# Feed-forward attention of a hybrid layer: score products on halves of the array's rows, and the last unit's maxima in the attention instead of among the experts

## The edit

The operands no longer fill 128 rows. Heads are laid out in pairs: an even head on rows 0 to 49 (48 products and 2 shift rows), an odd head on rows 64 to 113. A score matmul contracts 50 rows, a maximum's matmul 48. The two score matmuls of a pair are issued one behind the other, on different row halves and into different PSUM banks; they wait until both banks are free. Maxima are issued one by one; 16 in a row (one head) are on the same half. Of the keys there is one version instead of two, and the zeros and their fills are gone. A unit's operand load is 18 DMAs instead of 12, each query DMA half as large; a unit's shift load is 4 DMAs instead of 2.

The order in a step was: score pair, maxima, score pair, maxima, piece, values, maxima, maxima. It is now: score pair, maxima, maxima, score pair, maxima, piece, values, maxima. The maxima of the next batch's first unit are no longer made among the experts, but in the attention, whose plan then has 256 maxima in 64 steps instead of 192. The gap in the list of pieces is 4 steps instead of 12, and the sync engine's order of loads is changed.

```diff
-        q_op = fsb("q_op", [P, F_HEADS, T], BF16)
-        k_op = fsb("k_op", [P, 2, F_KV, T], BF16)
+        q_op = fsb("q_op", [P, F_HEADS // 2, T], BF16)
+        k_op = fsb("k_op", [P, F_KV, T], BF16)
...
-        REST = 12
+        REST = 4
...
-            pe.matmul(PS[:, first + n % number, :], q_op[:, REP * u + h, qt * P:(qt + 1) * P],
-                      k_op[:, 0, u, half * HALF:(half + 1) * HALF], start=True, stop=True).then_inc(F["mx"], 1)
+            pe.matmul(PS[:, MAX_AT + n % MAX_BANKS, :], q_op[rows, 2 * u + p, qt * P:(qt + 1) * P],
+                      k_op[rows, u, half * HALF:(half + 1) * HALF], start=True, stop=True).then_inc(F["mx"], 1)
...
-            units = F_KV if more and not tail else F_KV - 1
+            units = F_KV if more else F_KV - 1
...
-                due = quarter * AHEAD // 4 if quarter <= ahead else NM + int((quarter - ahead) * PACE / 4)
+                due = quarter * AHEAD // 4 + 1 if quarter < ahead else NM + 1 + (quarter - ahead) * PACE // 4
...
-                for h in heads:
-                    i = g * REP + h
-                    if i >= SCORE_BANKS:
-                        pe.wait_ge(F["p"], i - SCORE_BANKS + 1)
-                    pe.matmul(PS[:, i % SCORE_BANKS, :], k_op[:, 1, u, kt * P:(kt + 1) * P],
-                              q_op[:, REP * u + h, qh * HALF:(qh + 1) * HALF], start=True, stop=True).then_inc(F["sc"], 1)
+                i = g * REP + 2 * p
+                if i + 1 >= SCORE_BANKS:
+                    pe.wait_ge(F["p"], i + 2 - SCORE_BANKS)
+                for r in range(2):
+                    rows = slice(TILE * r, TILE * r + PRODUCTS + 2)
+                    pe.matmul(PS[:, (i + r) % SCORE_BANKS, :], k_op[rows, u, kt * P:(kt + 1) * P],
+                              q_op[rows, 2 * u + p, qh * HALF:(qh + 1) * HALF], start=True, stop=True).then_inc(F["sc"], 1)
...
-                for part in range(4):
-                    if part < 2:
-                        scores(g, range(2 * part, 2 * part + 2))
-                    elif part == 2 and g:
-                        values(g - 1)
...
+                scores(g, 0)
+                maxima(4 * g)
+                maxima(4 * g + 1)
+                scores(g, 1)
+                maxima(4 * g + 2)
+                if g < len(beside) and beside[g]:
+                    piece_tensor(pe, beside[g], tail, more)
+                if g:
+                    values(g - 1)
+                maxima(4 * g + 3)
...
-        def experts_tensor(pe, more):
-            def maximum(n):
...
-                maxima_tensor(pe, 0, F_KV - 1, n, BESIDE_AT)
+        def experts_tensor(pe):
...
-                    if piece == ("normed", 1):
-                        dve.memset(q_op[:, :, :], 0.0).then_inc(blank, 1)
```

More of the change, by code:

```diff
@@ L38 @@
 REP = F_HEADS // F_KV
-SHIFT = 64
+PRODUCTS, TILE = 48, 64
 EXPERTS, FF, CAPACITY = 8, 256, 1280
@@ L806, in program @@
         """.split()}
-        f_fills = [(k_op[0:SHIFT, :, :, :], 0.0), (k_op[SHIFT:, 0, :, :], 0.0), (k_op[SHIFT:, 1, :, :], 1.0),
+        f_fills = [(k_op[TILE - 32:TILE, :, :], 1.0), (k_op[2 * TILE - 32:, :, :], 1.0),
                    (v_aug[:, :, :, F_DIM + 1:], 0.0), (v_aug[:, :, :, F_DIM:F_DIM + 1], 1.0), (ones[:, :], 1.0),
                    (count[:, 0, :], 0.0)]
-        blank = signal("f_blank")
         weights_in = signal("f_weights_in")
@@ L1097, in parts_sync @@
             sp.wait_ge(F["pw"], 6 * 16)
-        SLOT_LOADS = 6 + 3 * 2
+        SLOT_LOADS = 2 * (6 + 3)
         ld = [signal(f"f_ld{u}") for u in range(F_KV)]
@@ L1106, in operands_sync @@
                 for qp in range(3 - kp):
-                    sp.dma_start(q_op[row:row + F_DIM, REP * u:REP * (u + 1), :],
-                                 q_dram[qp, REP * F_DIM * u:REP * F_DIM * (u + 1)].rearrange("(h d) n -> d h n", d=F_DIM)
-                                 ).then_inc(ld[u], 16)
+                    src_ = q_dram[qp, REP * F_DIM * u:REP * F_DIM * (u + 1)].rearrange("(p r d) n -> r d p n", r=2, d=F_DIM)
+                    for r in range(2):
+                        rows = slice(TILE * r + row, TILE * r + row + F_DIM)
+                        sp.dma_start(q_op[rows, 2 * u:2 * u + 2, :], src_[r]).then_inc(ld[u], 16)
                     row += F_DIM
-                rows = slice(row - F_DIM * (3 - kp), row)
                 part = k_dram[kp, F_DIM * u:F_DIM * (u + 1), :]
                 src_ = part[None, :, :].to_broadcast([3 - kp, F_DIM, T])
-                for ver in range(2):
-                    sp.dma_start(k_op[rows, ver, u, :], src_).then_inc(ld[u], 16)
+                for r in range(2):
+                    rows = slice(TILE * r + row - F_DIM * (3 - kp), TILE * r + row)
+                    sp.dma_start(k_op[rows, u, :], src_).then_inc(ld[u], 16)
         def operands_loaded(sp):
@@ L1125, in program, with maxima_tensor, shift_tensor, maxima_vector @@
         SCORE_BANKS, MAX_BANKS = 3, 3
[L1127 to L1131, removed]
+        MAX_AT = SCORE_BANKS
+        def maxima_tensor(pe, u, k, n):
             h, qt, half = n // (2 * NT), n // 2 % NT, n % 2
-            if at == MAXIMA_AT and i >= number or n >= number:
-                pe.wait_ge(F["mxd"], i - number + 1)
+            r, p = divmod(h, 2)
+            rows = slice(TILE * r, TILE * r + PRODUCTS)
+            if k or n >= MAX_BANKS:
+                pe.wait_ge(F["mxd"], k * NM + n + 1 - MAX_BANKS)
             if n == 0 and k:
                 pe.wait_ge(F["lo2"], k)
-            pe.matmul(PS[:, first + n % number, :], q_op[:, REP * u + h, qt * P:(qt + 1) * P],
-                      k_op[:, 0, u, half * HALF:(half + 1) * HALF], start=True, stop=True).then_inc(F["mx"], 1)
-        def shift_tensor(pe, k, at=MAXIMA_AT):
+            pe.matmul(PS[:, MAX_AT + n % MAX_BANKS, :], q_op[rows, 2 * u + p, qt * P:(qt + 1) * P],
+                      k_op[rows, u, half * HALF:(half + 1) * HALF], start=True, stop=True).then_inc(F["mx"], 1)
+        def shift_tensor(pe, k):
             pe.wait_ge(F["m"], k + 1)
-            pe.transpose(PS[0:REP * NT, at[0], 0:P], m_tok[:, :], ident[:, :]).then_inc(F["mt"], 1)
-        def maxima_vector(dve, k, n, at=MAXIMA_AT):
-            first, number = at
+            pe.transpose(PS[0:REP * NT, MAX_AT, 0:P], m_tok[:, :], ident[:, :]).then_inc(F["mt"], 1)
+        def maxima_vector(dve, k, n):
             dve.wait_ge(F["mx"], k * NM + n + 1)
@@ L1148, in maxima_vector, with shift_vector @@
                 dve.wait_ge(F["m"], k)
-            dve.tensor_reduce(mpart[:, n:n + 1], PS[:, first + n % number, :], AX, ALU.max).then_inc(F["mxd"], 1)
-        def shift_vector(dve, u, k, at=MAXIMA_AT):
+            dve.tensor_reduce(mpart[:, n:n + 1], PS[:, MAX_AT + n % MAX_BANKS, :], AX, ALU.max).then_inc(F["mxd"], 1)
+        def shift_vector(dve, u, k):
             dve.wait_ge(F["mxd"], (k + 1) * NM)
@@ L1158, in shift_vector @@
             dve.wait_ge(F["mt"], k + 1)
-            dve.tensor_scalar(sh[:, u, 0, :], PS[0:REP * NT, at[0], 0:P], -1.0, None, ALU.mult).then_inc(F["hi2"], 1)
+            dve.tensor_scalar(sh[:, u, 0, :], PS[0:REP * NT, MAX_AT, 0:P], -1.0, None, ALU.mult).then_inc(F["hi2"], 1)
             dve.wait_ge(F["hi2"], k + 1)
-            dve.scalar_tensor_tensor(sh[:, u, 1, :], PS[0:REP * NT, at[0], 0:P], -1.0, sh[:, u, 0, :], ALU.mult,
+            dve.scalar_tensor_tensor(sh[:, u, 1, :], PS[0:REP * NT, MAX_AT, 0:P], -1.0, sh[:, u, 0, :], ALU.mult,
                                      ALU.subtract).then_inc(F["lo2"], 1)
@@ L1166, in shift_sync, with maxima_plan @@
             for i in range(2):
-                sp.dma_start(q_op[SHIFT + i:SHIFT + i + 1, REP * u:REP * (u + 1), :].rearrange(
-                    "o h (j n) -> o (h j) n", n=P), sh[:, u, i, :]).then_inc(F["shl"], 16)
-        def maxima_plan(tail, more):
-            units = F_KV if more and not tail else F_KV - 1
+                for r in range(2):
+                    row = TILE * r + PRODUCTS + i
+                    sp.dma_start(q_op[row:row + 1, 2 * u:2 * u + 2, :].rearrange("o p (j n) -> o (p j) n", n=P),
+                                 sh[2 * NT * r:2 * NT * (r + 1), u, i, :]).then_inc(F["shl"], 16)
+        SHIFT_LOADS = 4
+        def maxima_plan(more):
+            units = F_KV if more else F_KV - 1
             plan, done, ahead = [], 0, NM * 4 // AHEAD
@@ L1182, in maxima_plan, with scores @@
                 plan.append(now)
+            assert done == NM * units and plan[-1] == []
             return plan
         def attention_tensor(pe, tail, more):
-            beside, plan = pieces_by_step(tail, more), maxima_plan(tail, more)
-            def scores(g, heads):
+            beside, plan = pieces_by_step(tail, more), maxima_plan(more)
+            def scores(g, p):
                 u, st = divmod(g, STEPS)
                 qh, kt = st // NT, st % NT
-                for h in heads:
-                    i = g * REP + h
-                    if i >= SCORE_BANKS:
```

(85 more changed lines are left out.)

## The program it belongs to

```python
def _gqa(x, qw, qb, kw, kb, vw, vb, ow, ob):        # 16 heads of 8, 4 key-value heads
    q = (x @ qw + qb).reshape(B, S, 16, 8).transpose(0, 2, 1, 3)
    k = (x @ kw + kb).reshape(B, S, 4, 8).transpose(0, 2, 1, 3)
    v = (x @ vw + vb).reshape(B, S, 4, 8).transpose(0, 2, 1, 3)
    k = jnp.repeat(k, 4, axis=1); v = jnp.repeat(v, 4, axis=1)
    attn = softmax(einsum('bhqd,bhkd->bhqk', q, k) / sqrt(8))
    return einsum('bhqk,bhkd->bhqd', attn, v).transpose(0, 2, 1, 3).reshape(B, S, 128) @ ow + ob
# then a norm, a gate with the top 2 of 8 experts (128 -> 256 -> 128, GELU), a norm and the residual
```

## Where the time went without the edit

| | |
|---|---|
| median of three runs | 4161.57 us |
| the profiled execution's span | 4158.0 us |
| TensorE matmuls busy | 3549.6 us (85%) |
| TensorE weight loads busy | 1968.6 us (47%) |
| VectorE busy | 2958.4 us (71%) |
| ScalarE busy | 1959.2 us (47%) |
| chain of waits that ended last, by engine | TensorE 67%, VectorE 18%, DMA 4%, ScalarE 4% |
| the same chain, by line | values L1205 11%, scores L1195 9%, maxima's matmuls L1137 9%, reductions L1149 4% |

### Its profile

How to read it: one execution, slowest core, us unless ns; L and a number is a source line. 1 busy time by engine, 2 the same in 40 slices (tenths; PEclk the granted TensorE clock), 3 DMA queues, 4 the chain that set the end, 5 groups by cost and what they waited for, 6 DMA issues and landing times.

```text
span 4158.0 us, 59306 instructions
## 1 busy us (share of the span) xinstructions
PE 3549.6 (85%) x20114; PEld 1968.6 (47%) x20306; DVE 2958.4 (71%) x8467; ACT 1959.2 (47%) x3734; POOL 730.8 (18%) x544
## 2 busy tenths in 40 slices
PE   5676675698998998987999999999698998999997
PEld 4565664122235234245677767777122225234245
DVE  5978978786848758724786867776786848858813
ACT  3333322276674665653333333333266673664652
POOL 3222222000000000000554545454100000000000
PEclk8777777699999999998999999999699999999998
DMA  2011010100010010000000000000200010010000
GB/s 59 1 31 23 8 31 27 33 22 13 1 33 2 1 33 1 1 1 32 1 1 1 1 1 1 1 1 3 58 21 13 1 33 2 1 33 1 1 1 21
DMA packets 63023, 57.56 MB, mean 14 GB/s; under 512 B 12480, under 2 KB 46592, under 8 KB 62720
## 3 DMA queue, kind: packets, MB, share of 16 engines
q1 hardware_dynamic: 62720, 53.77, 5.1%
HBM read 41.03 MB, written 12.19 MB: 13 GB/s over the span
## 4 chain that ended last, share of the span: by engine, by line
PE 67%; DVE 18%; DMA 4%; ACT 4%; issue 3%; SPq 2%; PEld 1%; PEldq 0%; another core or an unknown queue 0%; DVEq 0%; ACTq 0%; POOL 0%; POOLq 0%
PE ps L1205 11%; PE ps L1195 9%; PE ps L1137 9%; PE ps L1573 5%; PE ps L1308 5%; PE ps L1327 5%; PE ps L1601 5%; DVE mpart L1149 4%; DVE work L651 4%; DVE best L648 3%; PE ps L1587 2%; PE ps L1484 2%; DMA k_op<-k_dram 2%; ACT probs L1278 2%; PE ps L560 2%
## 5 line engine op out<-in xcount | busy, mean ns | idle before, releaser
L1149 DVE TENSOR_REDUCE mpart<-ps 128x1 f32<-128x512 f32 x2048 | 1282.8, 684 | 316.7 <-PE ps L1137 255.0
L1278 ACT ACTIVATE probs<-ps 128x512 f32<-128x512 f32 x2048 | 1059.8, 602 | 448.1 <-PE ps L1195 433.4
L1195 PE MATMUL ps<-q_op,k_op 128*128 128x512 bf16 x1980 | 653.8, 387 | 125.8 <-ACT probs L1278 51.8
L1137 PE MATMUL ps<-k_op,q_op 128*128 128x512 bf16 x1924 | 697.6, 401 | 73.4 <-DMA k_op<-k_dram 37.5
L1205 PE MATMUL ps<-probs,v_aug 128*32 128x512 f32 x4096 | 551.1, 610 | 2.3 <-ACT probs L1278 0.4
L1137 PEld LDWEIGHTS ps<-k_op,q_op 128*128 128x128 bf16 x2048 | 170.1, 98 | 626.9 <-DVE mpart L1149 437.5
L1195 PEld LDWEIGHTS ps<-q_op,k_op 128*128 128x128 bf16 x2048 | 191.8, 98 | 579.9 <-ACT probs L1278 364.5
L1629 ACT ACTIVATE c_p<-ps,c_shift 128x128 f32<-128x128 f32 (+7 forms) x256 | 190.4, 744 | 529.2 <-DVE c_shift L1673 529.2
L1719 POOL TENSOR_TENSOR c_p<-c_p,c_rec 128x128 f32<-128x128 f32 (+7 forms) x256 | 293.6, 1148 | 265.4 <-DVE c_rec L1680 264.7
L1371 DVE SCALAR_TENSOR_TENSOR src<-ps,wt,src 128x128 f32<-128x128 f32 x512 | 144.1, 344 | 260.3 <-PE ps L1327 260.3
L1601 PEld LDWEIGHTS ps<-c_pT,c_v 128*128 128x128 f32 x2304 | 286.4, 192 | 56.9 <-issue 49.0
(11 more groups left out here) (230 smaller groups left out, 4743.8 us busy)
## 6 DMA issues: line engine op xcount, KB each, us to landing
q_op<-q_dram SPq DMA_DIRECT2D x192, 64.0 KB
v_win<-v_dram SPq DMA_DIRECT2D x32, 320.0 KB, 7.3
q_dram<-q_part SPq DMA_DIRECT2D x24, 256.0 KB, 2.2
k_op<-k_dram SPq DMA_DIRECT2D x64, 48.0 KB
v_dram<-v_tok SPq DMA_DIRECT2D x4, 512.0 KB, 3.4
f_w<-in_L_ffn_w SPq DMA_DIRECT2D x2, 1024.0 KB
k_op<-k_dram SPq DMA_DIRECT2D x64, 32.0 KB
out<-x SPq DMA_DIRECT2D x1, 2048.0 KB, 8.7
```

The lines of the kernel that those rows point to most:

```text
L1137: pe.matmul(PS[:, first + n % number, :], q_op[:, REP * u + h, qt * P:(qt + 1) * P], k_op[:, 0, u, half * HALF:(half + 1) * HALF], start=T ...
L1149: dve.tensor_reduce(mpart[:, n:n + 1], PS[:, first + n % number, :], AX, ALU.max).then_inc(F["mxd"], 1)
L1195: pe.matmul(PS[:, i % SCORE_BANKS, :], k_op[:, 1, u, kt * P:(kt + 1) * P], q_op[:, REP * u + h, qh * HALF:(qh + 1) * HALF], start=True, st ...
L1278: act.activation(probs[:, g % 2, h, :], PS[:, i % SCORE_BANKS, :], ACT.Exp, scale=scale).then_inc(F["p"], 1)
```

## Timing with the edit

New time over old: 1.0636, so slower.

The changed kernel took 4437.53 us in the median of four executions (4401.0 to 4472.18); the kernel before took 4160.89. The ratio is 1.0636, 95% interval 1.0577 to 1.0694: slower by 6.4%, where 2.9% faster was forecast. The ratio leaves out the longest of the four, 4472.18 us, which counts as a slow run because it lies over 1.5% above the fastest.

What follows compares the result with a forecast made beforehand. TensorE was taken to bound the kernel in attention and experts. Steps with maxima (-86 us), batch starts (-10), experts (-54) and returning maxima (+27) summed to -123 us, about 4039; predicted 4040 us, range 3965 to 4115.

Steps and rivals of the forecast that it cites:

- Two score matmuls of a pair run at once: Attention steps with maxima: the pair's two score matmuls overlap on TensorE, so a step loses two of about 0.21 us, 0.42 us.
- A step with maxima falls from 3.04 to 2.7 or 2.75 us: Attention: 0.3 us less in each of 288 steps of both blocks, -86 us, with VectorE's four reductions (2.48 us) the next limit.
- The experts give 54 us: Four expert stages lose 64 maxima each at 0.21 us, 13.5 us a stage, as TensorE has no gap there: -54 us.
- The 256 maxima that come back in the attention cost 27 us: Attention: maxima taken from the experts return in four batches, 19 steps each, adding 0.3 to 0.4 us a step: +27 us.
- The strongest way to slower, 4200 us: Attention rival: no overlap or exposed weight loads, and bank waits starving ScalarE; 0.1 us more in 512 steps; slower given 0.06.

## Looking back

### Why the prediction was wrong

**The main cause is TensorE's clock, and the step that failed is the forecast's silence on it.** The forecast, 4040 us, was added up from steps read at nearly full clock (0.98 and 1.00 in the rows it rests on) and took for granted that the changed stretches would keep it; a slower clock stood in the sum at nothing. With maxima and scores both on half of the array's rows the mean granted clock fell from 0.921 to 0.798: 1150 us more of the span at 1.2 GHz, all in the changed stretches, where the clock fell from 0.98 to 0.74 and 0.72. A step takes 4.55 us at that clock and 2.64 at full, so a microsecond at half clock holds 0.42 us of loss. The four executions give a like factor: they took 4401.0, 4419.9, 4455.1 and 4472.2 us at mean clocks of 0.817, 0.812, 0.801 and 0.798; between the first and the last lie 196 us at half clock and 71 us of time, 0.36 each. With these factors the additional half clock costs 410 to 480 us, and without it the profiled execution of 4470 us would be at 3990 to 4060, 100 to 170 below before. The forecast lies in that range, but it is an estimate and no kernel here reached it.

**What shows that it is the rows.** In one layout, with order, loads and waits the same, only the maxima's rows were changed, the added ones meeting zeros in the keys. With maxima on 48 rows the kernel took 4421 and 4494 us at clocks of 0.821 and 0.804; with maxima on all 128 rows it took 4197 us at 0.909 to 0.915. With both on all rows, and the new order of the steps kept, it took 4192 us at 0.918, so the order isn't the cause. Half-row maxima with whole-row scores kept the clock too (0.908 in the kernel before, 0.907 in the changed one). Why the chip grants less to such a mixture isn't shown. The Trainium skill, in "TensorE: Matmul & The Clock Gate", section "HAM oscillation — how this bites in real kernels", ties a falling clock to waits in which TensorE idles. The trace agrees for 19 of 24 falls in the changed stretches, such as one at 859 us behind waits of 0.82 and 0.78 us; but then the clock stayed at half for 215 us with TensorE busy for 213.45 of them, and with the maxima alternating between the halves it stayed at full for 72 us in which TensorE idled for 18%. So idling isn't what kept it down.

**"Two score matmuls of a pair run at once": right.** Two take 0.39 us, one alone 0.38. The Trainium skill says the same of matmuls on distinct row groups in "TensorE: Matmul & The Clock Gate", section "The mechanism" (Part 3), and the trace agrees by those numbers.

**"A step with maxima falls from 3.04 to 2.7 or 2.75 us": right where the clock is full,** with 2.64, and the limit is the one that was named, VectorE's four reductions of 2.48 us. At half clock it is 4.55 us, with TensorE as the limit.

**"The experts give 54 us": right,** 55 measured (65.6 to 51.8 us a stage, four stages). It is 1.3% of the time, and it is hidden in the total.

**"The 256 maxima that come back in the attention cost 27 us": too little, as far as a run shows it.** With all rows whole, the full clock and the new order, the stretches from first to last score matmul took 2016 us against 2007 before, although their four expert stages are 55 us shorter. So something near 60 us was given back there. The new order of the step and more loads for each unit are in that figure; they weren't told apart.

**"The strongest way to slower, 4200 us: halves don't overlap, or ScalarE starves": wrong.** They overlap, and at full clock VectorE sets the step, not ScalarE. The rival that came true, a slower TensorE clock, was given no time and no chance, though the clock stood beside the rows that were read. Its price could have been worked out from them: values of 1.06 us and six times 0.21 us for four maxima and two pairs are 2.3 us of TensorE a step, doubled 4.6; measured were 4.55.

**What stays open.** The same step pattern ran at full clock around 1300 us and at half clock from 859 to 1074. Waits of TensorE stand ahead of most falls before and after the change; before, the clock came back within 3 to 10 us, here after 7 to 259. What brings it back, or fails to, wasn't isolated, nor why it fell five times without such a wait. Alternating the halves took away two thirds of the additional half-clock time between the shortest executions (972 us against 1610, 657 before) and less between the longest (1320 against 1806), at 4192 to 4315 us; why part of it stays isn't known.

### What to carry to other kernels

A change that leaves matmuls the same length but on fewer rows of the array can cost the clock, and the clock multiplies everything TensorE does there, the untouched matmuls too: here it turned a gain of 0.4 us a step into a loss of 1.5. Read the granted clock by stretch before and after, ahead of any other row, and price the lower level as a rival of its own. If only some matmuls go to halves, count the changes between half-row and whole-row matmuls as well: with score pairs on halves and maxima on all rows, at 0.11 us a change they took back all that the pairs gave (a step of 3.04 us, as with nothing paired).

### What the runs showed of the hardware that was not expected

- Long half clock with TensorE nearly never idle (213.45 of 215 us busy): 1582 to 1806 us at half clock with scores and maxima both on halves and 32 maxima in a row on one, 972 to 1320 with them alternating, 657 before, 688 to 809 where one or both kinds ran on all 128 rows.
- Behind waits of TensorE of 1.5 us in sum the clock fell in the kernel before as well as in the changed one; before it was back after 3 to 10 us, with every row whole in the changed order after 3 to 14, with scores and maxima on halves after up to 259.
- A change between a 48- or 50-row and a 128-row bf16 matmul puts the next one 0.32 us behind instead of 0.21, and its weights begin to load only when the one in flight is nearly through; among 128-row matmuls 0.21 us apart the loads are hidden. In an expert stage with 64 lone maxima this cost 13.5 us (79.1 against 65.6).
- A lone half-row maximum and one of the two scores behind it start together (1314.18 and 1314.19 us in the changed kernel), so overlap comes also without being arranged.
- The kernels that fell to half clock scatter: 4401 to 4472 us, and 4192 to 4315 us with the halves alternating, where the kernel before stays within 4158 to 4171 in 14 executions beside these runs.
